# First normalisation with x resident and in place, mixing product by product, in an eight-core RWKV-style layer

**Trace summary.** How to read it: one execution, slowest core, us unless ns; L and a number is a source line. 1 busy time by engine, 2 the same in 40 slices (tenths; PEclk the granted TensorE clock), 3 DMA queues, 4 the chain that set the end, 5 groups by cost and what they waited for, 6 DMA issues and landing times.

```text
span 1192.8 us, 19190 instructions; the slowest of 8 cores (1177.0 to 1192.8 us)
## 1 busy us (share of the span) xinstructions
PE 1000.7 (84%) x6374; PEld 653.3 (55%) x6374; DVE 652.5 (55%) x967; ACT 392.9 (33%) x719; POOL 104.3 (9%) x209
## 2 busy tenths in 40 slices
PE   7587659899899999779999983949999996588991
PEld 4354426566566666446666651626666664355660
DVE  0779863344324353245987665413444466557987
ACT  2678751101111111012355853401111115476110
POOL 1540001000000001000140000000000000000000
PEclk9698969999899999989999996979999998889995
DMA  9752139899857878997496026798666621100212
GB/s 223 180 164 64 55 87 195 190 194 188 176 96 153 188 152 185 186 245 253 107 195 128 2 40 164 154 275 227 119 115 111 118 64 54 56 16 1 96 72 118
DMA packets 52079, 161.18 MB, mean 135 GB/s; under 512 B 5776, under 2 KB 16144, under 8 KB 51984
## 3 DMA queue, kind: packets, MB, share of 16 engines
q0 software_dynamic: 17280, 62.92, 31.8%
q1 hardware_dynamic: 32976, 88.59, 25.5%
q10 hardware_dynamic: 1728, 8.45, 1.8%
HBM read 197.56 MB, written 21.10 MB: 183 GB/s over the span
## 4 chain that ended last, share of the span: by engine, by line
PE 42%; DMA 19%; DVE 17%; issue 11%; ACT 9%; DVEq 1%; SPq 1%; ACTq 0%; POOL 0%; POOLq 0%
PE ps L538 39%; DMA ffst<-wt_ffn 12%; DMA wsl<-wt_o 4%; DVE M L793 3%; ACT aT L650 2%; ACT aT L602 2%; DMA xp<-x1s 2%; ACT Xh L657 2%; DVE X L775 2%; DVE Xh L893 2%; DMA xa<-xB 1%; DVE absacc L811 1%; PE ps L481 1%; DVE x4a L775 1%; DVE w_t L823 1%
## 5 line engine op out<-in xcount | busy, mean ns | idle before, releaser
L538 PE MATMUL ps<-M,wsl 128*128 128x342 bf16 (+1 forms) x2304 | 344.0, 312 | 34.4 <-DVE M L793 22.5
L538 PEld LDWEIGHTS ps<-M,wsl 128*128 128x128 bf16 x2304 | 227.1, 99 | 151.1 <-issue 40.2
L538 PE MATMUL ps<-mb,wsl 128*128 128x342 bf16 (+2 forms) x1536 | 230.3, 312 | 44.5 <-ACT Xh L626 27.3
L538 PE MATMUL ps<-Xh,wsl 128*128 128x342 bf16 (+1 forms) x1536 | 226.6, 310 | 16.0 <-DVE x4a L918 16.0
L538 PEld LDWEIGHTS ps<-mb,wsl 128*128 128x128 bf16 x1536 | 150.6, 98 | 124.1 <-issue 47.1
L538 PEld LDWEIGHTS ps<-Xh,wsl 128*128 128x128 bf16 x1536 | 150.7, 98 | 92.2 <-issue 17.1
L618 ACT ACTIVATE r_t<-ps 128x342 f32<-128x342 f32 (+2 forms) x96 | 43.7, 456 | 358.2 <-PE ps L538 275.4
L538 PE MATMUL ps<-Xh,w 128*128 128x342 bf16 (+1 forms) x768 | 115.3, 312 | 11.0 <-DVE x4b L918 4.1
L538 PEld LDWEIGHTS ps<-Xh,w 128*128 128x128 fp8e4 x768 | 75.9, 99 | 51.1 <-issue 14.4
L602 ACT ACTIVATE aT<-xa,vec,c1mug 128x342 f32<-128x342 f32 (+1 forms) x144 | 85.0, 662 | 29.3 <-DVE M L793 19.2
L913 DVE TENSOR_TENSOR tmp<-ps,r_t 128x342 f32<-128x342 f32 (+1 forms) x48 | 24.5, 511 | 111.5 <-PE ps L538 98.9
(11 more groups left out here) (92 smaller groups left out, 759.0 us busy)
## 6 DMA issues: line engine op xcount, KB each, us to landing
ffst<-wt_ffn SPq DMA_DIRECT2D x64, 512.0 KB, 7.3
sx<-xB SPq DMA_DIRECT2D x24, 344.0 KB, 7.4
xa<-xB SPq DMA_DIRECT2D x24, 344.0 KB, 3.2
X<-xB SPq DMA_DIRECT2D x12, 688.0 KB, 43.9
x1s<-X ACTq DMA_DIRECT2D x12, 688.0 KB, 9.9
xp<-x1s SPq DMA_DIRECT2D x48, 172.0 KB, 4.6
wsl<-wt_r POOLq DMA_DIRECT2D x16, 512.0 KB, 9.3
wsl<-wt_k POOLq DMA_DIRECT2D x16, 512.0 KB, 8.6
```

The costliest lines, as they stand in the source:

```text
L538: mm = e.matmul(bank(key)[:, lo:W], lhs[:, k, :], rhs, start=(k == 0), stop=(k == CH - 1))
```

**Timings so far.**

| what | value |
|---|---|
| median of 3 runs | 1196.44 us (1190.69 to 1199.34) |
| the profiled execution's own time | 1194.41 us |
| its span on the slowest core, core 7 | 1192.8 us (cores 1177.0 to 1192.8) |
| TensorE / VectorE / ScalarE / GpSimd busy | 84% / 55% / 33% / 9% |
| granted TensorE clock, mean over the span | 0.925 of 2.4 GHz |
| TensorE busy, 0 to 160 us | 106.7 us |
| VectorE busy, 0 to 160 us | 112.1 us |
| DMA moved over the span | 161.18 MB in 52,079 packets |

**Computes.**

```python
h  = layernorm(x, ln1_g, ln1_b);  hp = shift(h)          # x: (4, 2048, 2048) f32
xr = mu_r * h + (1 - mu_r) * hp                          # the same for xk, xv
r  = sigmoid(xr @ Wr.T);  k = xk @ Wk.T;  v = xv @ Wv.T
ek = exp(u + k);  wkv = ek * v / (ek + 1e-8)
y  = x + (r * wkv) @ Wout.T
h2 = layernorm(y, ln2_g, ln2_b)                          # then a second mix: xr2, xk2
y  = y + sigmoid(xr2 @ cWr.T) * (square(relu(xk2 @ cWk.T)) @ cWv.T)
x  = layernorm(x + y)
s  = mean(abs(weight));  wt = clip(round(weight / (s + 1e-10)), -1, 1)
out = layernorm(x + x @ (wt * s).T + bias)
```

**Modification.** x stays resident in f32: blocks 0 and 2 in `za`, block 1 in `zb` (in two parts of `M` that block 2's products overwrite later). Each block is read once; statistics, normalisation in place and mixing work on that copy. Block 2 is loaded once block 0 is mixed. The mixing goes product by product: all 16 chunks of r, then of k, then of v, through eight `aT` tiles. Normalisation is spread through the r product; the squares of the next block stand in product n of block n, and the next block's row operations (mean, variance, inverse root, shift) at fixed places of the v product. Nine weights are loaded first, in two more slots that share their bytes with `ffst`; nine units per block stand first. GpSimd makes the boundary column once per product, not once per chunk pair. The loads of the feed-forward weight wait for those 27 units, and its 32 sums stand in slices 3 to 8 instead of 2 to 7.

```diff
-EARLY = 7
+HEAD = 3
+EARLY = 3 * HEAD
 def unit_order():
-    head = [("r", 0), ("k", 0), ("v", 0), ("r", 1), ("k", 1), ("v", 1), ("r", 2)]
-    order = [(w, s, b) for b in range(3) for w, s in head]
-    for s in range(2, SL):
-        for w in "rkv":
-            if (w, s) not in head:
-                order += [(w, s, b) for b in range(3)]
+    order = [(w, s, b) for b in range(3) for w in "rkv" for s in range(HEAD)]
+    order += [(w, s, b) for s in range(HEAD, SL) for w in "rkv" for b in range(3)]
...
-    freed = [ring1[i % 7] for i in range(41, 48)]
+    rkv = ring1 + [16, 17] + [ring1[i % 7] for i in range(48 - EARLY)]
+    freed = rkv[41:48]
...
-    sx = at("sx", [128, 8, 2, XP], F32, 10816)
+    za = at("za", [128, CH, XP], F32, 10816)
+    zb = [at(f"zb{j}", [128, 8, XP], F32, 33024 + 11008 * (3 * j + 2)) for j in range(2)]
...
-    xa = at("xa", [128, 4, 2, XP], F32, XIN)
+    wsl += [at(f"wsl{16 + j}", [128, CH, 128], BF16, XIN + 4096 * j) for j in range(2)]
...
+    aT2 = at("aT2", [128, 4, 344], F32, o_)
...
+    def mix1(m):
+        return (aT if m % 8 < 4 else aT2)[:, m % 4, :]
...
 def sync_prog(e):
-        for g in range(8):
-            load_sx(0, g)
-        for g in range(4):
-            load_xa(0, g)
-        for g in range(8):
-            load_sx(1, g)
-        for g in range(4, 8):
-            load_xa(0, g)
-        for g in range(8):
-            load_sx(2, g)
-        for n in (1, 2):
+        for n in range(3):
+            if n == 2:
+                e.wait_ge(s_l1, 48)
+                e.wait_ge(s_zs1, 1)
             for g in range(8):
-                load_xa(n, g)
+                e.dma_start(out=xz(n, 2 * g, 2), in_=xB[n, :, 2 * g:2 * g + 2, :]).then_inc(s_x[n][g], 16)
...
-        e.wait_ge(s_l1, 144)
+        e.wait_ge(s_mm, 9 * HEAD)
         for h in range(32):
...
 def scalar_prog(e):
+        for n in range(3):
+            for j in range(3):
+                for k in range(16):
+                    scaled1(n, j, k)
+                    if j == n and k % 2 and n < 2:
+                        square1(n + 1, k // 2)
+                    if n and j == 0 and k % 4 == 2 and k // 4 < HEAD:
+                        evict("r", k // 4, n - 1)
+                        evict("k", k // 4, n - 1)
+                    if n < 2 and j == 2 and k == 3:
+                        math_mean(n + 1)
+                    if n < 2 and j == 2 and k == 7:
+                        math_rstd(n + 1)
...
 def vector_prog(e):
+        math(0)
         for n in range(3):
-            math(n)
             z1(n, 0)
-            for g in range(8):
-                if g < 7:
-                    z1(n, g + 1)
-                lerp1(n, g)
-                if n >= 1 and g == 2:
-                    evict_v(0, n - 1)
-                if n >= 1 and g == 5:
-                    evict_v(1, n - 1)
+            for j in range(3):
+                for k in range(16):
+                    if j == 0 and k % 2 == 0 and k < 14:
+                        z1(n, k // 2 + 1)
+                    lerp1(n, j, k)
+                    if n and j == 0 and k % 4 == 3 and k // 4 < HEAD:
+                        evict_v(k // 4, n - 1)
+                    if n < 2 and j == 2 and k == 5:
+                        math_var(n + 1)
+                    if n < 2 and j == 2 and k == 11:
+                        math_shift(n + 1)
...
-                if s < 8:
-                    for h in range(6 * (s - 2) + 2 * b, min(6 * (s - 2) + 2 * b + 2, 32)):
+                if s < 9:
+                    for h in range(6 * (s - 3) + 2 * b, min(6 * (s - 3) + 2 * b + 2, 32)):
                         absum(h)
```

More of the change, by code:

```diff
@@ L56, in eviction_counts @@
 def eviction_counts():
+    head = [(w, s, b) for b in range(3) for s in range(HEAD) for w in "rkv"]
     act, dve, counts = 0, 0, {}
-    for key in ORDER:
+    for key in head + ORDER[len(head):]:
         if key[0] in ON_ACT:
@@ L91, in load_plan @@
         if key[0] in "rkv":
-            slots.append(ring1[i % 7])
+            slots.append(rkv[i])
         elif key[0] in ("o", "ck"):
@@ L193, in build_program @@
         c2[n] = at("c2" + n, [128, 2, CH], F32, o_); o_ += 128
-    fx1 = at("fx1", [128, 3, 2], F32, o_); o_ += 32
-    fx2 = at("fx2", [128, 3, 2], F32, o_); o_ += 32
+    zs1 = at("zs1", [128, CH, 2], F32, o_); o_ += 128
     gx1 = at("gx1", [128, CH], F32, o_); o_ += 64
@@ L208, in build_program @@
     s_vec, s_ones, s_con = sem("s_vec"), sem("s_ones"), sem("s_con")
-    s_sx = [sem(f"s_sx{i}") for i in range(8)]
-    s_xa = [sem(f"s_xa{i}") for i in range(4)]
+    s_x = [[sem(f"s_x{n}{g}") for g in range(8)] for n in range(3)]
     s_xp = [sem(f"s_xp{i}") for i in range(8)]
-    s_w = [sem(f"s_w{i}") for i in range(16)]
+    s_w = [sem(f"s_w{i}") for i in range(18)]
     s_mm, s_ea, s_ed = sem("s_mm"), sem("s_ea"), sem("s_ed")
@@ L217, in build_program @@
     s_y, s_z = sem("s_y"), sem("s_z")
-    s_a1, s_l1, s_fix1, s_fx = sem("s_a1"), sem("s_l1"), sem("s_fix1"), sem("s_fx")
+    s_a1, s_l1, s_fix1, s_zs1 = sem("s_a1"), sem("s_l1"), sem("s_fix1"), sem("s_zs1")
     s_v1 = sem("s_v1")
@@ L247, in build_program, with xz @@
     MIXI = {key: i for i, key in enumerate(MIX)}
+    def xz(n, k, size):
+        if n == 1:
+            return zb[k // 8][:, k % 8:k % 8 + size, :]
+        return za[:, k:k + size, :]
+    def mix1(m):
+        return (aT if m % 8 < 4 else aT2)[:, m % 4, :]
     def bank(key):
@@ L393, in load @@
                 e.dma_start(out=wsl[j][:, :, :], in_=wt[w][s]).then_inc(s_w[j], 16)
-        e.wait_ge(s_sx[4], 16)
+        e.wait_ge(s_x[0][4], 16)
         for i in range(EARLY):
@@ L411, in pool_prog, with fix @@
         e.wait_ge(s_con, 8)
-        f = 0
-        for g in range(8):
[L414 to L439, removed]
+        e.wait_ge(s_z, 8)
+        e.tensor_copy(zs1[:, :, :], za[:, :, 2:4]).then_inc(s_zs1, 1)
+        def fix(z, cst, j, out, gate, value, after, done_sem, f):
             if f:
-                e.wait_ge(s_fk, 1)
-            e.tensor_mul(gx1[:, :], zs[:, :, 1], c2["mug"][:, j, :]).then_inc(s_gx, 1)
-            e.tensor_mul(gx2[:, :], zs[:, :, 0], c2["ng"][:, j, :]).then_inc(s_gx, 1)
+                e.wait_ge(*after)
+            e.tensor_mul(gx1[:, :], z[:, :, 1], cst["mug"][:, j, :]).then_inc(s_gx, 1)
+            e.tensor_mul(gx2[:, :], z[:, :, 0], cst["ng"][:, j, :]).then_inc(s_gx, 1)
             e.wait_ge(s_gx, f + 1)
-            e.tensor_add(gx1[:, :], gx1[:, :], c2["mub"][:, j, :]).then_inc(s_gx, 1)
+            e.tensor_add(gx1[:, :], gx1[:, :], cst["mub"][:, j, :]).then_inc(s_gx, 1)
             e.wait_ge(s_gx, f + 2)
-            e.tensor_add(gx2[:, :], gx2[:, :], c2["nb"][:, j, :]).then_inc(s_gx, 1)
+            e.tensor_add(gx2[:, :], gx2[:, :], cst["nb"][:, j, :]).then_inc(s_gx, 1)
             e.wait_ge(s_gx, f + 4)
@@ L452, in fix2 @@
             e.tensor_add(out, gx1[:, :], gx2[:, :]).then_inc(done_sem, 1)
+        e.wait_ge(s_zs1, 1)
+        for j in range(3):
+            fix(zs1, c1, j, M[:, MPOS["rkv"[j]], 0, :, 2], s_l1, 16 * (j + 1), (s_fix1, j), s_fix1, 5 * j)
+        i = EARLY
+        while LOADS[i] != ("ck", 0):
+            load(i)
+            i += 1
         e.wait_ge(s_z, z_count(3))
@@ L459, in pool_prog @@
         e.wait_ge(s_zs, 1)
-        fix2(0, mb[:, :, 2], s_lk, 16, s_fk, 0)
+        fix(zs, c2, 0, mb[:, :, 2], s_lk, 16, (s_fix1, 3), s_fk, 15)
         while LOADS[i][0] == "ck":
@@ L463, in pool_prog @@
             i += 1
-        fix2(1, Xh[:, 0, 0:16, 2], s_lr, 16, s_fr, 5)
+        fix(zs, c2, 1, Xh[:, 0, 0:16, 2], s_lr, 16, (s_fk, 1), s_fr, 20)
         while i < len(LOADS):
@@ L473, in ln1_stats @@
                 q = 8 * n + g
-                e.wait_ge(s_sx[g], 16 * (n + 1))
+                e.wait_ge(s_x[n][g], 16)
                 for c in range(2):
-                    mm = e.matmul(ps[P_SUM][:, 0:343], ones[:, :], sx[:, g, c, 0:343],
+                    mm = e.matmul(ps[P_SUM][:, 0:343], ones[:, :], xz(n, 2 * g + c, 1)[:, 0, 0:343],
                                   start=(g == 0 and c == 0), stop=(g == 7 and c == 1))
@@ L518, in unit @@
             for k in range(CH):
-                if w == "r" and first:
-                    if b == 0 and k % 2 == 0:
-                        e.wait_ge(s_fix1, k // 2 + 1)
+                if w in ("r", "k", "v") and first:
+                    j = "rkv".index(w)
+                    if b == 0 and k == 0:
+                        e.wait_ge(s_fix1, j + 1)
                     elif b:
-                        e.wait_ge(s_l1, 48 * b + 3 * k + 1)
-                if w in ("k", "v") and first and b and k == 0:
-                    e.wait_ge(s_l1, 48 * (b + 1))
+                        e.wait_ge(s_l1, 48 * b + 16 * j + k + 1)
                 if w == "ck" and first and b:
@@ L548, in tensor_prog @@
                 ln1_stats(2)
-            if key == ("k", 8, 0):
+            if key == ("k", 9, 0):
                 e.wait_ge(s_abs, 33)
```

(112 more changed lines are left out.)

**Outcome.** The kernel now needs 0.59% more time.

The changed kernel takes 1202.4 us (median of 11 runs) against 1196.64 us (11 runs): the ratio is 1.0059, 95% interval 1.0032 to 1.0085, so 0.6% slower. The forecast was 1183 us.

What follows compares the result with a forecast made beforehand. Up to 167 us the first normalisation and mixing, on VectorE and ScalarE, bound the kernel. Mixing 13 us later, 5 less to the first sum and 21 less behind the sums gave -13 us: 1183 us, range 1162 to 1204.

Steps and rivals of the forecast that it cites:

- within 1%: Whole kernel: the case that its time changes by less than 1% either way, chance 0.37.
- 6 us for evictions that VectorE must wait for: In the mixing: evictions that hold VectorE up add 6 us to the mixing's end.
- two v units remain, then seven to the first sum of absolute values, 21 us after the mixing: Behind the mixing: nine units at 2.32 us each before the first sum, 21 us where it was 26.
- 13 earlier: Behind the sums: 13 - 5 - 21 = -13 us, and everything later shifts with it.
- The mixing ends at 180 us: End of the mixing: 29 + 69 + 64 + 6 + 6 + 6 = 180 us, 13 later than before.
- The second and third products: Mixing products without normalisation: paced by ScalarE's scaling, 0.66 us against VectorE's 0.57, so 10.6 us each.
- The eight squares in block 1's k product: In block 1's second mixing product: all eight squares of 0.76 us stand there and add 6 us.
- The 6 us for the row operations: In the mixing: the row operations add 6 us to its end.
- x resident removes the wait for xa: In the mixing: the wait for xa from 37.5 us, 13.8 us long, goes because x stays resident.
- Nine units fewer behind the sums, -21 us: Behind the sums: they end at slice 8 instead of 7, so nine units fewer remain, 21 us saved.
- The 32 sums did keep the pace of their loads: Feed-forward sums of absolute values: the 32 go at the pace of their loads, 127 us, as before.
- The way to slower: Block 2's statistics, squeezed into one product, fall to 1.2 GHz: mixing ends near 205 us, kernel 1208; slower had chance 0.13.

**Why the prediction was wrong.**

**The main cause.** The change is slower because its three v units per block wait for PSUM banks that ScalarE frees too late. TensorE waited 33.3 us for those evictions between 29 and 190 us, where the kernel before had no such wait (29 to 167 us). Nine units (r, k and v of three slices) stand together in a block's head and six banks turn in a ring, so each v unit needs the bank of its own block's r unit. ScalarE evicts that r only in the next block's first product, and for the last block only after the whole mixing, one r, v pair after the other. With those evictions moved into the block's own v product, and a slot for each evicted slice, the kernel went from 0.6% slower than before (ratio 1.0059, 1.0032 to 1.0085) to 1.7% faster (0.9828, 0.9771 to 0.9885), and the last of the 27 head units ended at 179.8 us instead of 202.5. The two ratios come from separate comparisons, each against runs of the kernel before beside it; the second rests on two runs of the edited kernel.

The measured time lies near the upper end of the stated range, and "within 1%" had a chance of 0.37. That is width and not insight: the wait that made the kernel slower was priced at 6 us for evictions that VectorE must wait for, and stood in no rival.

**The step that failed: "two v units remain, then seven to the first sum of absolute values, 21 us after the mixing".** It took for granted that the v units run beside the last product and that nothing holds the remaining two. In fact none of the three had started. Each ran alone for about 4 us between an eviction of r and one of v, and the first sum came 34.2 us after the mixing (219.9 - 185.7). 16.8 of them are the three v units, where about 5 had been counted; the seven units behind took 16.2, as forecast, and the eviction before the sum 1.2 more. With the evictions early, v1 and v2 ended 5.2 us after the mixing. Of the 22 us by which the end of the r, k, v stage missed the forecast (8.7 later than before instead of 13 earlier), 13 lie in this step, 6 in the mixing's end and 5 in the units saved behind the sums, while the sums were 1.5 us shorter. The diff had all that this needs: the order of units, the six banks, and the place of the evictions in ScalarE's program. It wasn't followed from unit to bank to eviction.

**The mixing ends at 180 us: measured 185.7.** Near, but by terms that miss in both directions.

- The second and third products were put at ScalarE's 0.66 us each, 64 us in all. That was the duration of one activation, not the distance between the starts of two. Block 2 made 31 products in 17.38 us, 0.56 each, with ScalarE and VectorE in step. For six such products this makes 54 us, 10 less.
- For evictions that VectorE waits for, 6 us had been set aside. The waits alone were 13.8 us, and six evictions of v at about 1.0 us came on top.
- The eight squares in block 1's k product: 6 us forecast, waits of 7.7 measured. TensorE's statistics set the pace, 2.31 us per two chunks, and not ScalarE's sum. Putting the squares beside the normalisation, on top of the early evictions, brought the mixing's end forward by 6.5 to 8.8 us, core by core.
- The 6 us for the row operations were not measured by themselves.

The Trainium skill (ScalarE: Activation LUTs, What ACT_TABLE_LOAD costs) says that an activation on N columns takes 186 + 0.833 N ns, that each per-partition operand adds about 93 ns, and that neighbours overlap by about 93 ns. The scaling here has two such operands, scale and bias. By that rule, as an estimate, one on 342 columns takes 657 ns and the next starts after 564; the trace agrees, with 662 ns for one and starts 561 ns apart.

**x resident removes the wait for xa: right, but small.** Block 0, from the first normalisation to that of block 1, went from 50.7 us (29.07 to 79.72) to 42.3 (29.88 to 72.15). The 13.8 us that the chain of waits showed for that transfer were mostly time in which VectorE had other work; its own idle time there was 6.5 us. Blocks 1 and 2 gave the gain back and more: 47.3 and 40.1 us before, 63.4 and 50.1 after.

**Nine units fewer behind the sums, -21 us: right in kind.** From the last sum to the last v it took 153.8 us instead of 170.1, which is 16 less. With the first sum 26.5 us later instead of 8, and the 32 sums 1.5 us shorter, this makes +8.7 us at the end of the r, k, v stage where -13 stood in the forecast. The 32 sums did keep the pace of their loads, 126 us against 127.5.

**The way to slower: the wrong one.** It was the statistics of block 2, squeezed into one product, at the 1.2 GHz level. They did set the pace in that product, but apart from the first group, behind 5.2 us of idling (2.63 us), at 1.15 us per four instructions, as in block 0 at the full clock; the mean granted clock from 108 to 120 us was 0.91. The clock was low elsewhere: see below.

**What the start of the loads does.** That the loads wait for 27 units is not what costs: in all six kernels measured the first sum follows the v eviction ahead of it at once. No run moved the start of the loads alone, since the buffers share bytes with two weight slots.

**What to carry to other kernels.**

When more units are put ahead of a stage than there are banks, write down for each unit whose bank it takes and where, in the evicting engine's own program order, that bank is freed; a unit whose bank is freed behind the stage doesn't run inside it. Units that stand ahead pay only if their banks are free: nine units were worth 1.3% over six with the evictions moved (0.9828 against 0.9961), and cost 1.0% (1.0059 against 0.9961) without. And price a stream of instructions by the distance of their starts, not by the duration of one.

The Trainium skill (Perfetto Trace Analysis, Matmuls) has it that independent groups of matmuls should rotate through different PSUM banks so that the evacuation of one overlaps the next. This kernel did rotate through six; the traces add that the ring must also be as long as the distance to the eviction in the other engine's order.

**What the runs showed of the hardware.**

A unit that runs alone between waits can take nearly twice as long. The stretches of the changed kernel in which one v unit ran (length us, busy us and instructions by engine, granted clock, DMA share, GB/s):

```profile
87.70:92.40 4.70, 4.68 (x16) 2.23 (x16) 2.20 (x4) 1.99 (x4) 0.00 (x0) 0.50 0.00 0
...
142.10:144.60 2.50, 2.45 (x16) 1.54 (x16) 0.89 (x2) 1.80 (x4) 0.00 (x0) 1.00 0.00 0
149.10:153.80 4.70, 4.69 (x16) 2.22 (x16) 2.20 (x4) 1.99 (x4) 0.00 (x0) 0.50 0.00 0
...
191.80:195.90 4.10, 4.10 (x16) 2.04 (x16) 0.00 (x0) 0.14 (x1) 0.00 (x0) 0.58 0.78 119
```

The unit at 142 us, behind a stretch of steady matmuls (TensorE 20.00 of 20 us busy from 120 to 140) and 1.97 us of idling, took 2.45 us at the full clock. Those at 88 and 149 us, each behind 4.49 us of idling, ran at 0.50, the 1.2 GHz level, and took 4.68 and 4.69 us; the one at 192 us, behind a unit at 0.61 and 2.11 us of idling, took 4.10 at 0.58. So a wait on a bank can be paid twice, once as the wait and once in the unit behind it: of the nine lone v units one took 2.45 us and eight took 3.8 to 4.7. In the kernel with early evictions of r the v units of block 2 ran on from one another behind the mixing, and the granted clock from 160 to 180 us was 1.00.
